# The ids of the one-hot tables: broadcast by DMA into SBUF, or spread by TensorE into PSUM

**Profiler page.** How to read it: one execution, slowest core, us unless ns; L and a number is a source line. 1 busy time by engine, 2 the same in 40 slices (tenths; PEclk the granted TensorE clock), 3 DMA queues, 4 the chain that set the end, 5 groups by cost and what they waited for, 6 DMA issues and landing times.

```text
span 416.0 us, 15285 instructions
## 1 busy us (share of the span) xinstructions
PE 338.5 (81%) x6256; PEld 316.2 (76%) x6256; DVE 221.0 (53%) x738; ACT 182.5 (44%) x353; POOL 296.0 (71%) x317
## 2 busy tenths in 40 slices
PE   0772769788788979799797979989797979978786
PEld 0661568778687879799797879988797879967686
DVE  1941496806765294906765195905856095811230
ACT  2254352544535444545443454534434454543533
POOL 6777777777777777777777777777777777777500
PEclk9996588999999989989898998989899998989969
DMA  4447712122212212122211212121121212212100
GB/s 111 145 146 202 177 46 70 53 60 59 64 54 57 59 50 66 51 58 56 59 52 56 59 50 64 54 58 53 54 60 53 62 50 60 55 50 54 50 5 1
DMA packets 19008, 27.51 MB, mean 66 GB/s; under 512 B 9984, under 2 KB 12544, under 8 KB 18986
## 3 DMA queue, kind: packets, MB, share of 16 engines
q0 software_dynamic: 9920, 20.34, 17.8%
q1 hardware_dynamic: 9066, 6.84, 5.9%
HBM read 27.15 MB, written 0.01 MB: 65 GB/s over the span
## 4 chain that ended last, share of the span: by engine, by line
POOL 60%; issue 21%; DMA 6%; PE 6%; DVE 5%; POOLq 1%; ACT 1%; SPq 0%; DVEq 0%
POOL rows L293 60%; DMA raw_table<-in_tbl_dram 3%; DVE onehot L690 3%; DMA ids_mm<-in_ids_dram 2%; PE gm L394 2%; PE mx L418 1%; DVE table_lo L674 1%; PE tp L377 1%; DMA rows<-in_tbl_dram,ids_sb 1%; ACT table_hi L535 1%; POOLq L289 0%; DVE feats L722 0%; PE mx L429 0%; PE mx L414 0%; PE idb L339 0%
## 5 line engine op out<-in xcount | busy, mean ns | idle before, releaser
L293 POOL DMA_INDIRECT rows<-in_tbl_dram,ids_sb x310 | 295.3, 952 | 95.9 <-issue 93.9
L690 DVE TENSOR_SCALAR onehot<-idb,row_of 125x512 fp32r<-125x512 f32 (+1 forms) x240 | 147.2, 674 | 90.5 <-PE idb L339 77.1
L362 PE MATMUL mx<-onehot,table_hi 125*128 125x256 f32 x424 | 114.8, 307 | 8.6 <-DVE onehot L690 7.3
L363 PE MATMUL mx<-onehot,table_lo 125*128 125x256 f32 x424 | 109.5, 294 | 0.0
L552 ACT ACTIVATE eT<-tp 128x512 f32<-128x512 f32 (+2 forms) x116 | 87.9, 822 | 39.3 <-PE tp L377 38.2
L362 PEld LDWEIGHTS mx<-onehot,table_hi 125*128 125x128 f32 x424 | 86.0, 203 | 10.9 <-issue 9.6
L377 PE MATMUL tp<-ident,rows 128*128 128x128 f32 x310 | 53.7, 299 | 43.6 <-DMA rows<-in_tbl_dram,ids_sb 38.0
L363 PEld LDWEIGHTS mx<-onehot,table_lo 125*128 125x128 f32 x424 | 86.5, 204 | 0.0
L377 PEld LDWEIGHTS tp<-ident,rows 128*128 128x128 f32 x310 | 38.1, 153 | 49.1 <-issue 48.4
L394 PE MATMUL gm<-eT 128*32 128x27 f32 x4096 | 57.3, 201 | 8.8 <-issue 6.4
L394 PEld LDWEIGHTS gm<-eT 128*32 128x32 f32 x4096 | 48.1, 116 | 18.9 <-issue 10.2
(11 more groups left out here) (28 smaller groups left out, 132.0 us busy)
## 6 DMA issues: line engine op xcount, KB each, us to landing
rows<-in_tbl_dram,ids_sb POOLq DMA_INDIRECT x310, 2.5
raw_table<-in_tbl_dram SPq DMA_DIRECT2D x7, 500.0 KB
dense_sb<-in_r_dense_features_dram SPq DMA_DIRECT2D x16, 64.0 KB, 2.0
w<-in_W_top_dram SPq DMA_DIRECT2D x1, 702.0 KB
w<-in_W_top_dram SPq DMA_DIRECT2D x1, 512.0 KB
ids_sb<-in_ids_dram SPq DMA_DIRECT2D x16, 13.0 KB
w1s<-in_W_top_dram SPq DMA_DIRECT2D x1, 256.0 KB, 4.7
w1d<-in_W_top_dram SPq DMA_DIRECT2D x1, 256.0 KB, 7.6
```

Of the source, the lines that this page charges most:

```text
L293: pool.indirect_dma_start(rows[t % 2][:, place.index(f), :], None, tables[f], bass.IndirectOffsetOnAxis(ids_sb[:, t, f:f + 1], 0)).then_in ...
L362: pe.matmul(looked, table_hi[:, j, c, :], onehot[q % OH][:, c, h, :], start=(c == 0), stop=False)
L363: last_mm = pe.matmul(looked, table_lo[:, j, c, :], onehot[q % OH][:, c, h, :], start=False, stop=(c == VC - 1))
L690: dve.tensor_scalar(onehot[q % OH][:, c, 0:in_pair(q), :], idb[q % 2][0:VP, 0:in_pair(q), :], row_of[:, c:c + 1], None, ALU.is_equal).then ...
```

**Starting point.**

| | before |
|---|---|
| time, median of 3 runs | 418.2 us |
| span of the profiled execution | 416.0 us |
| PE (TensorE matmul) busy | 338.5 us (81%) |
| POOL (GpSimd) busy | 296.0 us (71%) |
| DVE (VectorE) busy | 221.0 us (53%) |
| ACT (ScalarE) busy | 182.5 us (44%) |
| chain that ended last: POOL / issue | 60% / 21% |
| DMA packets, bytes | 19008, 27.51 MB, mean 66 GB/s |

**Reference program.**

```python
e = jnp.stack([tbl_0[ids[:, 0]], tbl_1[ids[:, 1]], ..., tbl_25[ids[:, 25]]], axis=1)   # 2048 x 26 x 128
sd = jnp.einsum('bfd,bd->bf', e, dense)                    # 26 products with the dense vector
ss = jnp.einsum('bfd,bgd->bfg', e, e)
pairs = ss[:, iu, ju]                                      # 325 pairs above the diagonal
h = jnp.concatenate([dense, sd, pairs, dense], axis=1)
h = jnp.maximum(h @ W_top1 + b_top1, 0.0)                  # 607 x 512
h = jnp.maximum(h @ W_top2 + b_top2, 0.0)                  # 512 x 256
y = h @ W_top3                                             # 256 x 1
```

**Modification.** The caller passes the ids of the seven tables a second time, as columns in the order of the samples (`id_columns`, 7 x 2048 int32). SyncE's queue loads two columns of a block at a time, broadcast to all 128 partitions, into one of two SBUF buffers; each such load waits until the compares that read the buffer before are done. VectorE compares from there. The casts of the ids to 16 bits, the 16-bit identity and TensorE's spread are gone, and with them the two PSUM buffers. The loads of pairs 2 and 3 stand in SyncE's program ahead of the loads of the next ids and dense rows.

```diff
         ids_sb = sb("ids_sb", [P, T, F], int32)
-        ids_mm = sb("ids_mm", [P, T, F], int32)
-        ids16 = sb("ids16", [P, T, F], fp16)
+        idb = [sb(f"idb{q}", [P, PAIRED, BS], int32) for q in range(2)]
...
-        idb = [pb(f"idb{j}", [P, PAIRED, BS]) for j in range(2)]
...
-            sp.dma_start(ids_mm[:, :, :], ids_t[:, 0:T, :]).then_inc(ids_mm_in, 16)
+
+            def load_pair(s, q):
+
+                if q >= 2:
+                    sp.wait_ge(onehot_ok, VC * (pairs_before(s) + q - 1))
+                elif not is_first(s):
+                    sp.wait_ge(onehot_ok, VC * (pairs_before(s) + q - 1))
+                m = in_pair(q)
+                at = slice(BS * s, BS * s + BS) if isinstance(s, int) else bass.ds(BS * s, BS)
+                sp.dma_start(idb[q % 2][:, 0:m, :],
+                             id_columns[PAIRED * q:PAIRED * q + m, at].partition_broadcast(P)
+                             ).then_inc(idb_in[q % 2], 16)
+
+            load_pair(0, 0)
+            load_pair(0, 1)
...
-            def next_ids(s):
-
-                sp.wait_ge(ids16_ok, s)
-                sp.dma_start(ids_mm[:, :, :], ids_t[:, bass.ds(T * s, T), :]).then_inc(ids_mm_in, 16)
-
-            next_ids(1)
+            load_pair(1, 0)
+            load_pair(1, 1)
...
             def next_tiles(s):
                 for t in range(T):
+                    load_pair(s, 2 + t)
 
                     sp.wait_ge(turned, fills_before(s - 1) + quads_of(s - 1) * (t + 1))
                     sp.dma_start(ids_sb[:, t:t + 1, :], ids_t[:, bass.ds(T * s + t, 1), :]).then_inc(ids_in[t], 16)
...
             with sp.Fori(2, S) as s:
-                next_ids(s)
+                load_pair(s, 0)
+                load_pair(s, 1)
                 next_tiles(s)
...
-            def spread_ids(s, q):
-
-                pe.wait_ge(ids16_ok, s + 1)
-                if q >= 2:
-                    pe.wait_ge(onehot_ok, VC * (pairs_before(s) + q - 1))
-                elif not is_first(s):
-                    pe.wait_ge(onehot_ok, VC * pairs_before(s))
-                for j in range(in_pair(q)):
-                    f = MATMUL_TABLES[PAIRED * q + j]
-                    for t in range(T):
-                        last_mm = pe.matmul(idb[q % 2][:, j, P * t:P * t + P],
-                                            ids16[:, t, f:f + 1].to_broadcast([P, P]), ident16[:, :],
-                                            start=True, stop=True)
-                last_mm.then_inc(ids_spread, 1)
...
-            def convert_ids(s):
-
-                dve.wait_ge(ids_mm_in, 16 * s + 16)
-                if not is_first(s):
-                    dve.wait_ge(ids_spread, pairs_before(s))
-                for j, f, m in runs(MATMUL_TABLES):
-                    last_op = dve.tensor_copy(ids16[:, :, f:f + m], ids_mm[:, :, f:f + m])
-                last_op.then_inc(ids16_ok, 1)
-
             def compare_ids(s, q, chunks=range(VC)):
 
-                dve.wait_ge(ids_spread, pairs_before(s) + q + 1)
+                dve.wait_ge(idb_in[q % 2], 16 if is_first(s) else 32 * s + 16 * (q // 2))
                 for c in chunks:
                     dve.tensor_scalar(onehot[q % OH][:, c, 0:in_pair(q), :], idb[q % 2][0:VP, 0:in_pair(q), :],
                                       row_of[:, c:c + 1], None, ALU.is_equal).then_inc(onehot_ok, 1)
```

More of the change, by code:

```diff
@@ L3, with dlrm_tower_kernel @@
 from contextlib import ExitStack
-def dlrm_tower_kernel(nc, dense, ids, tables, W_top1, b_top1, W_top2, b_top2, W_top3, y):
+def dlrm_tower_kernel(nc, dense, ids, id_columns, tables, W_top1, b_top1, W_top2, b_top2, W_top3, y):
     fp32 = mybir.dt.float32
@@ L159, in dlrm_tower_kernel @@
         ident = sb("ident", [P, P])
-        ident16 = sb("ident16", [P, P], fp16)
         RAW = 2
@@ L168, in dlrm_tower_kernel @@
         mx = [pb(f"mx{j}", [P, BANK]) for j in range(2)]
-        idb = [pb(f"idb{j}", [P, PAIRED, BS]) for j in range(2)]
         ids_in = [sem(f"ids_in{t}") for t in range(T)]
-        ids_mm_in = sem("ids_mm_in")
+        idb_in = [sem(f"idb_in{j}") for j in range(2)]
         dense_in = [sem(f"dense_in{t}") for t in range(T)]
@@ L184, in dlrm_tower_kernel @@
         row_of_ok = sem("row_of_ok")
-        ident16_ok = sem("ident16_ok")
         slots_zero = sem("slots_zero")
@@ L189, in dlrm_tower_kernel @@
         lo_ok = sem("lo_ok")
-        ids16_ok = sem("ids16_ok")
-        ids_spread = sem("ids_spread")
         onehot_ok = sem("onehot_ok")
@@ L445, in between @@
                 def between(j):
-                    if not last and j < 2:
-                        spread_ids(s + 1, j)
                     if j == GFILLS // 2:
@@ L475, in whole_block @@
                         turn(s, first, 1, k)
-                    spread_ids(s + 1, 2)
                     def between(j):
@@ L483, in between @@
                             layer3(T * s)
-                        if j == 1:
-                            spread_ids(s + 1, 3)
                     gram(s, first, 1, between)
@@ L512, in whole_block @@
                     layer1(T * s + 1, 1)
-            pe.wait_ge(ident16_ok, 1)
-            spread_ids(0, 0)
-            spread_ids(0, 1)
             pe.wait_ge(ident_ok, 1)
@@ L726, in whole_block @@
                 if not last:
-                    convert_ids(s + 1)
                     dve.wait_ge(looked_up, lookups_before(s + 1))
@@ L752, in _ @@
             dve.memset(eT[:, :, :, :, ITEMS:SLOT].rearrange("p t i c f -> p (t i c) f"), 0.0).then_inc(slots_zero, 1)
-            dve.wait_ge(ident_ok, 1)
-            dve.tensor_copy(ident16[:, :], ident[:, :]).then_inc(ident16_ok, 1)
-            convert_ids(0)
             dve.wait_ge(row_of_ok, 1)
@@ L776 @@
     n_tables = aps["ids"].shape[1]
+    columns = _np.ascontiguousarray(arrays["in_ids_dram"].reshape(128, -1, n_tables).transpose(2, 1, 0)[
+        [12, 13, 14, 15, 17, 18, 20]].reshape(7, -1))
+    arrays["in_id_columns_dram"] = columns
+    aps["id_columns"] = nc.dram_tensor("in_id_columns_dram", columns.shape, _mybir.dt.from_np(columns.dtype),
+                                       kind="ExternalInput").ap()
     y = nc.dram_tensor("out_0_dram", (aps["ids"].shape[0], 1), _mybir.dt.float32, kind="ExternalOutput").ap()
-    dlrm_tower_kernel(nc, aps["r_dense_features"], aps["ids"], [aps[f"tbl_{f}"] for f in range(n_tables)],
+    dlrm_tower_kernel(nc, aps["r_dense_features"], aps["ids"], aps["id_columns"], [aps[f"tbl_{f}"] for f in range(n_tables)],
                       aps["W_top1"], aps["b_top1"], aps["W_top2"], aps["b_top2"], aps["W_top3"], y)
```

**Effect.** Run time went up by 17.5%.

| | before | after |
|---|---|---|
| time, median | 418.32 us (4 runs, 417.86 to 419.2) | 490.72 us (4 runs, 488.37 to 495.09) |
| ratio | | 1.1747, 95% interval 1.1688 to 1.1807 |
| span of the profiled execution | 416.0 us | 488.3 us |
| POOL gathers: busy / idle before them | 295.3 / 95.9 us | 309.4 / 153.6 us |
| DVE compares: busy | 147.2 us | 94.2 us |

What follows compares the result with a forecast made beforehand. The prediction took GpSimd's gathers, one every 1.25 us, to bound the kernel. To 418 us it added 30 us for compares out of SBUF and nothing for loads or savings: 448 us, range 422 to 478.

Steps and rivals of the forecast that it cites:

- GpSimd's gathers bound the kernel, and TensorE's and VectorE's savings are worth nothing: GpSimd's 310 gathers, busy 295.3 us, set the time; sparing TensorE matmuls and VectorE casts ends no gather wait: about nothing.
- The broadcast loads run on SyncE's queue at low DMA use; I price them at nothing.: On SyncE's queue: the added broadcast loads were claimed to cost nothing, as DMA use is low.
- A compare out of SBUF holds GpSimd up: VectorE's compares beside GpSimd's gathers: reading SBUF instead of PSUM slows the gathers, 30 us, all on the path.
- The share of 20%: Part of the compares' 147.2 us that gathers lose, taken between 5% (tiny copies) and 78% (subtractions): 30 us.
- The halving of the compares' time: VectorE's compares out of SBUF in two-port mode: doubled rate would make them 74 us, the same shares giving 4 to 57 us.

**Why the prediction was wrong.**

The main cause of the 72 us is the place of the next ids' load in SyncE's program. It stands behind a 256 KB broadcast load that itself waits for the first compares of the next block; GpSimd, which sets the pace, then waits 61.3 us in all for ids (1.8 us before), 8 to 12 us at the start of six of its eight blocks. With the ids and dense rows put ahead of the broadcast load and nothing else moved, the time fell from 490.7 to between 440 and 456 us. With the order, the waits and the loads added to the kernel before, and the compares left in PSUM, it rose from 418 to 465.3 us.

Point by point:

- **GpSimd's gathers bound the kernel, and TensorE's and VectorE's savings are worth nothing.** Right for the kernel before and for the savings: VectorE's compares fell from 147.2 to 94.2 us and nothing was gained. GpSimd's column holds the whole loss (14.1 us more busy, 57.7 us more idle). What the prediction left out is that the gathers could be made to wait.
- **"The broadcast loads run on SyncE's queue at low DMA use; I price them at nothing."** This step failed. Bytes were the wrong thing to price. With the ids loaded ahead of them, 7 MB more cost 6 us, and the new order with 2 KB loads cost 6 us too; together they cost 47 us. The next ids used to be issued almost 22 us before they were needed. Behind the compares of the next block's first two tables they go out some 3 us before, and with a 256 KB load ahead of them they land 4 to 5 us after issue (medians 4.2 and 4.5). From there it is a ring: late ids, late rows, late Gram matrices, late compares, late ids. With order, waits and loads added and the compares in PSUM, a block took 52.8 us instead of 47.5 (32 us in six blocks), and most of the rest was lost in the first block; in the changed kernel a block took 57.3 us. The order and the slack of 3 us could be read from the diff and from one middle block of the kernel before; the price of the 256 KB ahead of the ids could only be estimated.
- **A compare out of SBUF holds GpSimd up.** The mechanism was right, and its size, 30 us, was somewhat high. The share of 20% was near: the gathers lost 21.3 us beside 94.6 us of compares, 23%. But it was taken of the 147 us that the compares need out of PSUM. With the ids loaded first and all else equal, a compare in SBUF instead of PSUM took the time from 424.4 to 448.3 us (444.3 to 452.9), and the gathers' busy time from 297.0 to 318.3 us. In the changed kernel itself it adds hardly anything: with the ids late the same step is worth 3 us (465.3 to 468.6), because a stretched gather only fills time in which GpSimd would wait for ids, and a burst of compares often falls into such a wait. By the Trainium skill, page "SBUF — State Buffer", section "Who interferes with whom", a one-source VectorE instruction from SBUF to SBUF can enter a two-port mode that locks GpSimd out; the traces agree: a gather that started with a burst of twelve such compares (4.83 us) took 4.91 us instead of 0.94. Two that ran beside a burst of eight lost only 0.2 and 0.3 us each; what decides between the two was not studied. The halving of the compares' time by which the prediction reckoned 74 us did not come: all compares took 94.2 us against 147.2, eight in a row 3.25 us against 5.35.
- **A thing that the prediction did not have:** taking the spread out of TensorE's program moved the program's loop. Its instructions were then fetched anew in each round (63 packets against 18), and TensorE stood still three times in each block, 6.2 us in one block, in the ring between rows and compares. With 18 unused transposes in front of the loop the packets fell to 18 and the time from 490.7 to 467.3 us. With the ids loaded first, no such loss can be told from the scatter (440 to 456 us with the fetches, 444 to 453 us without).

So the forecast of 448 us is near what the kernel takes with the ids loaded first (440 to 456 us), and that is partly luck: it had 30 us for the compare's source and nothing for the loads, and the runs show 24 and 6 us. The upper bound of 478 us had no room for the rest. Added up from before: order, waits and loads 47 us, the compare's source 3 us, the fetches 22 us (in this step TensorE's spread and VectorE's casts go too), together 72 us. Taken away in another order the shares are others, since the three overlap. With 18 unused transposes ahead, for example, the changed kernel took about as long as the one in which TensorE still spreads the ids (467.3 and 468.6 us), but GpSimd waited for ids only 12.1 us instead of 31.4, and its gathers were busy 336.2 us instead of 318.7.

What stays open: why ten transposes did not move the loop far enough and 18 did could not be read from the profile, which does not show where a block of instructions begins. The Trainium skill, page "Runtime: NRT & Kernel Launch", section "Instruction fetch mechanics", says that instructions are refilled in blocks of 16 KiB and that TensorE holds 128 KiB; the first agrees with 1.03 MB in 63 packets, the second no run here shows. Two smaller things ran along and were not separated: TensorE's granted clock, a mean of 0.86 of 2.4 GHz in the changed kernel against 0.92, and VectorE's own waits for the broadcast loads, 22.4 us in eight waits in the changed kernel, of which one at the start took 10.4 us and the others about 1.7 us each. The scatter of the two kernels with ids first and compares in SBUF was not explained either.

**What to carry to other kernels.**

When a load is put into a queue's program, look at what it waits for and at what stands behind it: everything behind inherits the wait and the transfer. Price it by the slack of its neighbours (when were they issued, when are they needed), not by its bytes, and put small loads that the pacing engine needs ahead of large ones that wait. When two costs lie on the same ring, neither shows its price alone: 6 and 6 us became 47, and 24 us became 3. Small delays cost little while they fit into the slack of the ring (3 us a block here); past it, the ring sets the pace, and each further delay is paid in every block.

**What the runs showed of the hardware.**

- A loop on TensorE whose program is otherwise the same runs with or without fetching its instructions in each round, depending on how many instructions stand in front of it: 63 packets and 490.7 us with none, 63 and 492.1 with ten unused transposes, 18 and 467.3 with 18, 19 packets and 468.1 with 64. Taking instructions away can so make a kernel slower.
- A compare took 735 ns out of PSUM and 477 ns out of SBUF (medians over all 240, most of them of 512 elements a partition), and eight in a row 5.35 and 3.25 us. While VectorE gained this, the gathers that GpSimd issued lost 21 us (297.0 to 318.3 us busy over 310 gathers). One gather stood through a whole burst of twelve compares (4.91 us beside 4.83 us).
- 256 KB broadcast loads on SyncE's queue raised the median landing time of GpSimd's gathers from 2.5 to 4.3 us at a mean of 82 GB/s, though the gathers go through another queue. This was with the ids ahead of them and the compares in PSUM; in the changed kernel, with GpSimd waiting more and a mean of 72 GB/s, the median stayed at 2.5 us.
